# Counting edges by node block: stationary matrices 128 columns wide in place of 98

## The chip, the cores and the metric

The kernel runs on one core of a Trainium2 chip. A time is the device time of one execution in microseconds (us). The engines are TensorE (PE; its weight loads are listed apart as PEld), VectorE (DVE), ScalarE (ACT), GpSimd (POOL) and SyncE (SP, which only issues transfers). A line such as L1079 is line 1079 of the kernel before. In the changed kernel the lines up to 1562 keep their numbers and the later ones are two higher.

## The reference

One graph layer: 12500 nodes with 256 features, 200000 edges. The edges have a source `src`, a target `dst` and a weight.

```python
edge_index = jnp.stack([src, dst])
xn = _layernorm(x, axis=-1)
# HW = xn @ W;  msgs = edge_weight[:, None] * HW[dst];  segment_sum(msgs, src) + b
x = x + gnn(xn, edge_index, edge_weight) + linear_attention(xn)   # 8 heads, elu + 1
# gate: top 2 of 8 experts, softmax of the two; relu(x @ W1 + b1) @ W2 + b2, weighted
x = x + experts(_layernorm(x, axis=-1))
```

The piece that matters here serves the `segment_sum`: the kernel sorts the edges by the block of 128 nodes to which their source belongs. There are NB = 98 blocks, and to sort, it first counts how many edges of each block lie in each column of edges.

## The kernel before, in words

The program is written out for each engine, with semaphores between the engines; each engine runs its instructions in the order in which they stand. Its stages follow one another:

1. Up to about 189 us: load the edges, count them by block, and on VectorE, beside it, rank them and pack them into words. ScalarE computes the layer norm's statistics of x at the same time, and SyncE writes zeros and blank rows to memory for later stages.
2. Up to about 217 us: tables of places from the counts (VectorE), while TensorE turns the packed words.
3. Up to about 690 us: the sort. VectorE makes one-hot matrices, TensorE looks up places and places records, ScalarE copies, GpSimd scatters lists to memory.
4. Then: read the lists back; gather messages and sum them by node, with the linear attention beside it; gate; experts.

The change lies in stage 1. The edges lie in columns of 128, one edge to each partition. The columns are taken in M = 25 batches of GS = 63. For each batch VectorE writes a one-hot matrix for each of the 63 columns (line 1567): 98 values in each partition, a 1 at the block of the edge and 0 elsewhere, bf16. There are two buffers, so VectorE may be two batches ahead: from the third batch on it waits for `s_hots_read`, the count of batches that TensorE has read (line 1566). TensorE waits for `s_hots`, and for each of the 63 columns loads the one-hot matrix as its stationary matrix (128 rows, 98 columns) and moves `half_mask` through it, 2 columns that mark the lower and the upper 64 edges (line 1079). What comes out is, for each block, the number of edges in each half. Four batches fill a bank of PSUM; ScalarE then copies its first 98 rows to `counts` (line 854) and signals `s_counts`.

Between two one-hot batches VectorE takes two steps of a generator, `ranks_and_words` (lines 1518 to 1560). It has steps for 18 batches: compares (line 1530) and adds (line 1535) that get shorter from one to the next, and at its end the words. After the last batch VectorE scales the statistics of x (lines 1577 to 1588), and waits for all seven copies of counts before line 1591, with which the tables begin. TensorE, after the last batch, turns the words (line 1094) and ranks (line 1100) 128 columns at a time, ScalarE copying each, and then does the small matmuls for the tables (line 1107). SyncE waits for the last batch and for the last turn (lines 488 and 489), and then loads the first rows for the sort (line 486).

Two matmuls of the sort have stationary matrices of 128 columns in bf16 and few moving columns. Line 1123 reads `hot_t` in pieces of 128 columns and moves 4; lines 1130 and 1133 read windows of `from_q`, whose rows have 130 columns, and move 3 columns and 1. Line 1142, with as wide a stationary matrix, moves 128 columns.

Of the kernel before, what the change touches and what calls it, by code (L numbers as in the profile page):

```python
# [50 lines left out]
def gps_layer(nc, x, src, dst, edge_weight, gnn_W, gnn_b, mix_Wq, mix_Wkv, mix_Wproj, mix_bproj,  # L51
# [4 lines left out]
    F32, BF16, I32 = mybir.dt.float32, mybir.dt.bfloat16, mybir.dt.int32  # L56
# [4 lines left out]
    P = 128  # L61
# [3 lines left out]
    NB = -(-N // P)  # L65
    LAST = N - (NB - 1) * P
    PAIRS = NB // 2
    HEADS, HD = 8, 32
    EXPERTS, _, HID = ffn_W1.shape
    KH = HID // P  # L70
    EPS = 1e-5
# [12 lines left out]
    GS = STEP * GC  # L84
# [51 lines left out]
    with ExitStack() as whole:  # L136
# [3 lines left out]
        def sb(name, shape, dtype, scope=whole):  # L140
            return scope.enter_context(nc.sbuf_tensor(name, shape, dtype))
# [39 lines left out]
        half_mask = sb("half_mask", [P, 2], BF16, sorting)  # L181
# [15 lines left out]
        counting = ExitStack()  # L197
# [5 lines left out]
        block_a = sb("block_a", [P, SEG * 2, P // 2], BF16, counting)  # L203
        rank_a = sb("rank_a", [P, SEG * 2, P // 2], BF16, counting)
        same = sb("same", [P, 3, SEG * 2, P // 2], BF16, counting)
        onehot = sb("onehot", [P, 2, GS, NB], BF16, counting)
        counting.close()
        rows = sb("rows", [P, STEP, 3, CG // 3 + 2], BF16, sorting)
        hot_t = sb("hot_t", [P, STEP, CG], BF16, sorting)
# [84 lines left out]
        bank = [whole.enter_context(nc.psum_tensor(f"bank{i}", [P, 512], F32)) for i in range(8)]  # L294
# [151 lines left out]
        BANK_BATCHES = 512 // (2 * GS)  # L446
# [613 lines left out]
        def _(pe):  # L1060
            pe.wait_ge(s_const, 3)
            pe.wait_ge(s_block, 1)
            for r in range(-(-SEG // 4)):
                if r >= 2:
                    pe.wait_ge(s_block_g, r - 1)
                for i in range(min(4, SEG - 4 * r)):
                    seg = 4 * r + i
                    last = nc.tensor.matmul(bank[7 - r % 2][:, i * P:(i + 1) * P],
                                            block_a[:, 2 * seg:2 * seg + 2, :].rearrange("p h j -> p (h j)"),
                                            ident_s[:, :], start=True, stop=True)  # L1070
                last.then_inc(s_block_psum, 1)

            for b in range(M):
                pe.wait_ge(s_hots, b + 1)
                if b == M - 1:
                    pe.wait_ge(s_block_g, -(-SEG // 4))
                for g in range(GS):
                    at = 2 * (b % BANK_BATCHES * GS + g)
                    last = nc.tensor.matmul(bank[b // BANK_BATCHES][0:NB, at:at + 2], onehot[:, b % 2, g, :], half_mask[:, :],  # L1079
                                            start=True, stop=True)  # L1080
                last.then_inc(s_hots_read, 1)

# [2 lines left out]
            for i in range(TURNED):  # L1085
# [5 lines left out]
                if i < SEG:  # L1091
                    for c in range(PIECES):
                        piece = word[:, c // 2, i, :].bitcast(BF16).rearrange("p (j c) -> p j c", c=2)[:, :, c % 2]
                        last = nc.tensor.matmul(ps[:, c * P:(c + 1) * P], piece, ident_s[:, :], start=True, stop=True)
                else:
                    if i == SEG:
                        pe.wait_ge(s_rank, 1)
                    for u in range(min(4, SEG - 4 * (i - SEG))):
                        seg = 4 * (i - SEG) + u
                        last = nc.tensor.matmul(ps[:, u * P:(u + 1) * P],  # L1100
                                                rank_a[:, 2 * seg:2 * seg + 2, :].rearrange("p h j -> p (h j)"),
                                                ident_s[:, :], start=True, stop=True)
# [68 lines left out]
            for m in range(M):  # L1171
                if m + 1 < M:
                    look(m + 1)
                g = 2 * m
# [23 lines left out]
            for i in range(-(-TC // 512)):  # L1198
                n = min(512, TC - 512 * i)
# [26 lines left out]
            for seg in range(RSEG):  # L1226
# [7 lines left out]
                for c in range(PIECES):  # L1234
                    last = nc.tensor.matmul(bank[4 + seg % 2][:, c * P:(c + 1) * P], joined[:, seg % 2, :, c],
                                            ident_bf[:, :], start=True, stop=True)
# [65 lines left out]
            for s in aggregate_turn(MIX_TURN // 2, 1):  # L1302
                if s == 0:
                    pe.wait_ge(s_mixw, 1)
                    for h in range(KC):
                        last = nc.tensor.transpose(bank[4][:, h * P:(h + 1) * P], ctx[:, h, :], ident[:, :])
                    last.then_inc(s_mixw_psum, 1)
                elif s == 2:
                    pe.wait_ge(s_mixw, 2)
                    for h in range(KC):  # L1310
                        last = nc.tensor.matmul(bank[5][:, h * C:(h + 1) * C], ctx_t[:, h, :], wp_t[:, h, :],
                                                start=True, stop=True)
# [187 lines left out]
        def _(dve):  # L1500
            steps = Steps(dve, s_dve)
            V = nc.vector
# [4 lines left out]
            def flat(t):  # L1507
                return t[:, :, :].rearrange("p s j -> p (s j)")
# [9 lines left out]
            def ranks_and_words():  # L1518


                H = P // 2
                steps.done(V.memset(flat(rank_a), 0.0))
                steps.done(V.tensor_scalar(bits_1, source, P - 1, 3, ALU.bitwise_and, ALU.logical_shift_left))
                steps.settle()
                added, made = {}, {}

                def compare(d):
                    if d > 3:
                        steps.reach(added[d - 3])
                    steps.done(V.tensor_tensor(same[:, d % 3, :, 0:H - d], block_a[:, :, d:H], block_a[:, :, 0:H - d], ALU.is_equal))  # L1530
                    made[d] = steps.mark()

                def add(d):
                    steps.reach(added[d - 1] if d > 1 else made[d])
                    steps.done(V.tensor_tensor(rank_a[:, :, d:H], rank_a[:, :, d:H], same[:, d % 3, :, 0:H - d], ALU.add))
                    added[d] = steps.mark()
                compare(1)
                yield
                for d in range(1, H):
                    if d + 1 < H:  # L1540
                        compare(d + 1)
                    add(d)
                    if d % 2 == 0:
                        yield
                steps.settle()
                steps.done(V.tensor_scalar(flat(same[:, 0, :, :]), flat(block_a), float(NB), float(PAD), ALU.is_ge, ALU.mult))
                dve.wait_ge(s_edges, 16 * N_EDGE_LOADS)
                steps.done(V.scalar_tensor_tensor(word_2, weight, 7, bits_1, ALU.bitwise_and, ALU.bitwise_or))
                steps.settle()
                V.tensor_tensor(flat(rank_a), flat(rank_a), flat(same[:, 0, :, :]), ALU.add).then_inc(s_rank, 1)  # L1550
                yield
                steps.done(V.tensor_scalar(word_2, word_2, 1 << 14, 16, ALU.bitwise_or, ALU.logical_shift_left))
                steps.done(V.tensor_scalar(bits_1, weight, 3, (1 << 13) - 1, ALU.logical_shift_right, ALU.bitwise_and))
                yield
                steps.settle()
                steps.done(V.scalar_tensor_tensor(word_1, target, 1 << 14, word_2, ALU.bitwise_or, ALU.bitwise_or))
                steps.done(V.tensor_scalar(source, weight, 16, 16, ALU.logical_shift_right, ALU.logical_shift_left))
                yield
                steps.settle()
                V.scalar_tensor_tensor(word_2, bits_1, 1 << 14, source, ALU.bitwise_or, ALU.bitwise_or).then_inc(s_words, 1)  # L1560

            other = ranks_and_words()
            for b in range(M):
                dve.wait_ge(s_block_g, min((b + 1) * GS - 1, NCOL - 1) // (4 * P) + 1)
                if b >= 2:
                    dve.wait_ge(s_hots_read, b - 1)
                V.tensor_tensor(onehot[:, b % 2, :, :].rearrange("p g (n u) -> p g n u", u=2),  # L1567
                                block_g[:, b * GS:(b + 1) * GS, :].unsqueeze(2).to_broadcast([P, GS, NB // 2, 2]),
                                iota_b[:, :].rearrange("p (n u) -> p n u", u=2).unsqueeze(1).to_broadcast([P, GS, NB // 2, 2]),
                                ALU.is_equal).then_inc(s_hots, 1)  # L1570
                for _ in range(2):
                    next(other, None)
# [231 lines left out]
            for nth, (a, b) in enumerate(PARTS):  # L1804
# [23 lines left out]
                if nth == 0:  # L1828
                    for i in range(-(-TC // 512)):
                        n = min(512, TC - 512 * i)  # L1830
# [80 lines left out]
            for slot in plain_turn(MIX_TURN // 2, 1):  # L1911
                if slot == 0:
                    dve.wait_ge(s_ctx, PAIRS)
                    for h in range(KC):
                        at = h * (P + 1)
# [331 lines left out]
```

## Time and profile before

| | us |
|---|---|
| median of 3 runs | 3883.38 |
| lowest, highest | 3883.0, 3886.62 |
| span of the profiled execution, the only time there is of it | 3887.8 |
| busy in that span: TensorE matmuls / weight loads | 2887.5 / 2386.0 |
| busy: VectorE / ScalarE / GpSimd | 2629.6 / 638.8 / 2506.9 |
| all 1575 counting matmuls, busy | 133.8 |
| all 25 one-hot batches, busy | 84.0 |

The profile is of one execution. Times in it are counted from the start of the span. "Idle before" is the time in which the engine did nothing before an instruction, and the arrow names what ended that. The ends of matmuls are modelled, and weight loads run beside matmuls. No engine is busy throughout, since the stages have different limits; the question for a change is which engine is waited for in its stage.

### The profile page before, as it was taken

The numbers are of one execution on the slowest core, as the hardware profiler recorded it, in microseconds if no ns is written. First come the engines' busy times: TensorE is split into PE (matmuls) and PEld (weight loads), VectorE is DVE, ScalarE is ACT, GpSimd is POOL, SyncE is SP. The second block draws the span as 40 slices with busy tenths as digits, with TensorE's granted clock in tenths as the row PEclk, the third lists the DMA queues.
The fourth block names the chain that finished last, engine by engine and source line by source line (L and its number), as shares of the span: only waits on it lengthen the run. The fifth ranks groups of instructions, "written<-read, shape, count | busy, mean of one in ns | idle before, by whom it ended". The sixth has DMA issues, their size and how long they took to land. (4 is left out here: it accounts for less than half of the span.)

```text
span 3887.8 us, 52674 instructions
## 1 busy us (share of the span) xinstructions
PE 2887.5 (74%) x16406; PEld 2386.0 (61%) x16407; DVE 2629.6 (68%) x6334; ACT 638.8 (16%) x1335; POOL 2506.9 (64%) x2431
## 2 busy tenths in 40 slices
PE   5947766476666767677777777777755799999998
PEld 5846666255555555555555555555532688888887
DVE  8899998365555555556888888888875444454444
ACT  8222222300000000000000000000023122122221
POOL 0037777477777777777777777777727378744444
PEclk9997777789899898988898989988977899999999
DMA  5857775633444343434444444444373365544443
GB/s 178 274 165 217 230 226 159 200 116 118 118 118 118 116 118 118 118 115 129 126 130 131 127 128 130 130 127 128 117 257 97 79 117 120 116 79 72 74 72 55
DMA packets 348240, 521.28 MB, mean 134 GB/s; under 512 B 54264, under 2 KB 267772, under 8 KB 348028
## 3 DMA queue, kind: packets, MB, share of 16 engines
q0 software_dynamic: 130944, 275.64, 28.3%
q1 hardware_dynamic: 166547, 187.72, 15.9%
q10 hardware_dynamic: 50537, 55.32, 4.7%
q8 instruction: 105, 1.72, 0.2%
q14 instruction: 107, 0.88, 0.1%
HBM read 378.21 MB, written 140.28 MB: 133 GB/s over the span
## 5 line engine op out<-in xcount | busy, mean ns | idle before, releaser
L721 POOL DMA_INDIRECT message<-h_table,records x1660 | 1597.3, 962 | 542.9 <-issue 526.6
L1213 PE MATMUL bank<-message,select 128*128 128x256 f32 x3320 | 891.4, 417 | 348.1 <-issue 305.0
L1783 DVE TENSOR_TENSOR acc<-acc,bank 128x256 f32 x1660 | 697.9, 420 | 552.0 <-PE bank L1213 381.4
L1213 PEld LDWEIGHTS bank<-message,select 128*128 128x128 f32 x3320 | 658.7, 206 | 532.3 <-issue 370.4
L765 POOL DMA_INDIRECT out<-acc,row_of x224 | 351.0, 1567 | 359.7 <-DVE acc L2192 236.8
L682 POOL DMA_INDIRECT lists<-placed,dest_i x300 | 351.1, 1170 | 331.6 <-ACT placed L898 237.4
L1776 DVE TENSOR_SCALAR select<-iota_n,records 128x128 f32<-128x128 f32 x1660 | 464.8, 360 | 15.0 <-ACT acc L939 13.1
L1461 PE MATMUL bank<-w,acc 128*128 x1792 | 407.7, 381 | 10.0 <-DVE acc L2176 9.9
L1448 PE MATMUL bank<-fx_t,acc 128*128 128x256 f32 x1792 | 407.0, 380 | 1.6 <-ACT fx_t L1034 1.6
L1448 PEld LDWEIGHTS bank<-fx_t,acc 128*128 128x128 f32 x1792 | 341.6, 191 | 48.8 <-issue 2.1
L1461 PEld LDWEIGHTS bank<-w,acc 128*128 128x128 f32 x1792 | 333.0, 191 | 53.2 <-issue 12.1
L2188 DVE TENSOR_TENSOR acc<-bank,table 128x256 f32<-128x256 f32 x224 | 84.6, 419 | 339.7 <-PE bank L1461 184.2
L754 POOL DMA_INDIRECT x_sorted<-acc,token_pos x196 | 191.9, 979 | 128.9 <-DVE acc L1876 69.5
L1347 PE MATMUL bank<-x_in,ident 128*128 128x256 f32 x196 | 95.5, 584 | 230.2 <-DVE act_kq L1951 230.2
L2176 DVE TENSOR_SCALAR acc<-bank,table 128x256 f32<-128x256 f32 x448 | 190.5, 478 | 42.5 <-PE bank L1448 33.1
L1347 PEld LDWEIGHTS bank<-x_in,ident 128*128 128x128 f32 x196 | 50.0, 277 | 258.7 <-DVE act_kq L1951 249.9
L983 ACT ACTIVATE exp_kq<-bank 128x512 f32<-128x512 f32 x49 | 29.3, 597 | 972.3 <-PE bank L1327 972.3
L1252 PE MATMUL bank<-w_cat,xt_in 128*128 128x256 f32 x784 | 188.1, 383 | 0.0
L1034 ACT ACTIVATE fx_t<-bank 128x512 f32<-128x512 f32 x112 | 66.9, 597 | 644.9 <-PE bank L1435 644.9
L1252 PEld LDWEIGHTS bank<-w_cat,xt_in 128*128 128x128 f32 x784 | 153.1, 195 | 22.5
L1949 DVE RECIPROCAL relu_kq<-exp_kq 128x512 f32<-128x512 f32 x49 | 164.3, 3353 | 1.7
L1079 PE MATMUL bank<-half_mask,onehot 128*98 128x2 bf16 x1575 | 133.8, 222 | 41.2 <-DVE onehot L1567 41.1
(307 smaller groups left out, 3657.8 us busy)
## 6 DMA issues: line engine op xcount, KB each, us to landing
rows<-block_dram SPq DMA_DIRECT2D x75, 514.5 KB
acc<-x_sorted SPq DMA_DIRECT2D x112, 260.0 KB, 2.9
message<-h_table,records POOLq DMA_INDIRECT x1660, 2.8
xt_in<-xt_dram SPq DMA_DIRECT2D x98, 256.0 KB, 2.9
x_sorted<-blank_rows ACTq DMA_DIRECT2D x42, 390.0 KB
lists<-zeros_list SPq DMA_DIRECT2D x8, 1664.0 KB, 15.1
read_back<-lists SPq DMA_DIRECT2D x13, 1024.0 KB, 6.7
x_sorted<-blank_rows SPq DMA_DIRECT2D x2, 6370.0 KB
```

Of the source, the lines that this page charges most:

```text
L682: pool.indirect_dma_start(out=lists, out_offset=Offset(ap=dest_i[:, c, i:i + 1], axis=0), in_=placed[:, c % 4, i * G8 * PIECES:(i + 1) * G ...
L721: pool.indirect_dma_start(out=message[:, k % SETS, j, :], out_offset=None, in_=h_table, in_offset=Offset(ap=records[:, k * SET + j, 0:1], ...
L754: pool.indirect_dma_start(out=x_sorted[half], out_offset=Offset(ap=token_pos[:, b, k:k + 1], axis=0), in_=acc[:, b, :], in_offset=None).th ...
L765: pool.indirect_dma_start(out=out, out_offset=Offset(ap=row_of[:, ring, j:j + 1], axis=0), in_=fy[:, slot, j, :], in_offset=None, compute_ ...
L1213: last = nc.tensor.matmul(ps, select[:, slot % 2, j, :], message[:, slot % SETS, j, :], start=True, stop=True)
L1252: last = nc.tensor.matmul(ps[:, u * C:(u + 1) * C], xt_in[:, half, k, u * P:(u + 1) * P], w_cat[:, k, cols:cols + C], start=(k == 0), stop ...
L1448: last = nc.tensor.matmul(bank[2 + 2 * slot + h // 2][:, h % 2 * 2 * P:(h % 2 + 1) * 2 * P], w1_now[:, slot, k * HID + h * P:k * HID + (h ...
L1461: last = nc.tensor.matmul(bank[6 + slot][:, j * C:(j + 1) * C], hid_t[:, slot, k, j * P:(j + 1) * P], w2_flat[:, ds(expert + k * C, C)], s ...
L1776: return V.tensor_scalar(select[:, k % 2, j, :], iota_n[:, :], records[:, k * SET + j, 1:2].bitcast(F32), records[:, k * SET + j, 2:3].bit ...
L1783: added = V.tensor_tensor(to, to, ps, ALU.add)
L1949: steps.done(V.reciprocal(relu_kq[:, :], exp_kq[:, :]))
L2176: last = V.tensor_scalar(hid_t[:, slot, h, :], bank[2 + 2 * slot + h // 2][:, h % 2 * 2 * P:(h % 2 + 1) * 2 * P], table_flat[:, ds(expert ...
```

## The change

The stationary matrix of each counting matmul has 128 columns: the 98 of its own group and the first 30 of the next group's, which lie behind them in the buffer. For that the one-hot buffers are flat, with 30 columns of padding behind the last group, which VectorE sets to zero once. The matmul writes all 128 rows of its 2 columns in PSUM. ScalarE copies the first 98 of them, as before.

```diff
-        onehot = sb("onehot", [P, 2, GS, NB], BF16, counting)
+        onehot = sb("onehot", [P, 2, GS * NB + P - NB], BF16, counting)
...
-                    last = nc.tensor.matmul(bank[b // BANK_BATCHES][0:NB, at:at + 2], onehot[:, b % 2, g, :], half_mask[:, :],
+                    last = nc.tensor.matmul(bank[b // BANK_BATCHES][:, at:at + 2], onehot[:, b % 2, g * NB:g * NB + P], half_mask[:, :],
                                             start=True, stop=True)
...
             other = ranks_and_words()
+            steps.done(V.memset(onehot[:, :, GS * NB:GS * NB + P - NB], 0.0))
+            steps.settle()
             for b in range(M):
...
-                V.tensor_tensor(onehot[:, b % 2, :, :].rearrange("p g n u -> p g n u", u=2),
+                V.tensor_tensor(onehot[:, b % 2, 0:GS * NB].rearrange("p (g n u) -> p g n u", g=GS, u=2),
```

On VectorE the memset stands ahead of the first one-hot batch, which then waits for it. First the kernel before, from the first compute instructions on:

```order
L1511 TENSOR_SCALAR bits<-src_i 128x1664 [waits s_sources,s_const]
L1513 CAST block_a<-bits 128x1664 [waits s_dve]
L1515 ISA [waits s_dve]
L1567 TENSOR_TENSOR onehot<-block_g,iota_b 128x6174 [waits s_block_g,s_const]
L1522 MEMSET rank_a 128x832
L1523 TENSOR_SCALAR bits<-src_i 128x1664
```

The changed kernel at the same place:

```order
L1511 TENSOR_SCALAR bits<-src_i 128x1664 [waits s_sources,s_const]
L1513 CAST block_a<-bits 128x1664 [waits s_dve]
L1515 ISA [waits s_dve]
L1563 MEMSET onehot 128x2x15 [waits s_const]
L1569 TENSOR_TENSOR onehot<-block_g,iota_b 128x6174 [waits s_block_g,s_dve]
L1522 MEMSET rank_a 128x832
```

One instruction has come in; it takes over the wait for the constants (`s_const`), and the batch waits for it (`s_dve`) and, as before, for the block numbers (`s_block_g`). The batch has the size that it had. On TensorE, in the difference of the two orders, the counting matmuls are in the same place and as many as before, and only their output is taller:

```order
 L1059 UNCONDITIONAL_BRANCH
 L1068 MATMUL bank<-ident_s,block_a 128x128 x13
-L1079 MATMUL bank<-half_mask,onehot 98x2 x1575
+L1079 MATMUL bank<-half_mask,onehot 128x2 x1575
 L1094 MATMUL bank<-ident_s,word 128x128 x52
```

Nothing has moved there, and no instruction has moved on the other engines.

## Rows read from the trace of the kernel before

**Rows 1.** Groups, 0 to 400 us: operation, shapes, count | busy us, mean ns | idle.
```profile
L1079 PE MATMUL bank<-half_mask,onehot 128*98 128x2 bf16 x1575 | 133.8, 222 | 41.2 <-DVE onehot L1567 41.1
L1079 PEld LDWEIGHTS bank<-half_mask,onehot 128*98 128x98 bf16 x1575 | 132.4, 201 | 42.6 <-DVE onehot L1567 42.6
```

**Rows 2.** Waits, 15 to 189 us: who for whom, us in total, times, longest.
```profile
DVE onehot L1567 <- PE bank L1079: 10.1, 5, 2.3
```

**Rows 3.** Order of time, 125 to 260 us: start, us, operation, count, idle before.
```profile
147.95 6.65 DVE L1567 TENSOR_TENSOR onehot<-block_g,iota_b 128x6174 bf16<-128x6174 bf16 x2
151.37 36.91 PE L1079 MATMUL bank<-half_mask,onehot 128*98 128x2 bf16 x441 [2.54 <-DVE onehot L1567]
156.89 3.38 DVE L1567 TENSOR_TENSOR onehot<-block_g,iota_b 128x6174 bf16<-128x6174 bf16 x1 [2.29 <-PE bank L1079]
...
178.24 3.38 DVE L1567 TENSOR_TENSOR onehot<-block_g,iota_b 128x6174 bf16<-128x6174 bf16 x1 [2.23 <-PE bank L1079]
181.53 0.76 DVE L1577 RECIPROCAL row_scale<-row_scale 128x98 f32<-128x98 f32 x1
...
183.52 0.26 DVE L1588 TENSOR_TENSOR row_shift<-row_neg,row_scale 128x98 f32<-128x98 f32 x1
188.14 1.01 PE L1094 MATMUL bank<-ident_s,word 128*128 128x128 bf16 x8
188.32 0.28 ACT L854 ACTIVATE counts<-bank 98x126 f32<-98x126 f32 x1 [4.66 <-PE bank L1079]
188.74 0.12 DVE L1591 MEMSET place_f<- 128x75 f32 x1 [4.96 <-ACT counts L854]
...
198.50 0.29 PE L1100 MATMUL bank<-ident_s,rank_a 128*128 128x128 bf16 x1 [0.20 <-ACT rank_g L866]
199.16 0.56 PE L1107 MATMUL bank<-tiles_f,tri_f 128*128 128x1 f32 x2 [0.37 <-DVE tiles_f L1612]
```

**Rows 4.** Order of time on TensorE, 258 to 272 us.
```profile
258.22 0.72 PE L1123 MATMUL bank<-place_bf,hot_t 98*128 98x4 bf16 x21 [4.90 <-DVE hot_t L1684]
258.81 0.17 PE L1130 MATMUL bank<-jump_bf,from_q 128*128 128x3 bf16 x1
...
259.42 0.17 PE L1133 MATMUL bank<-jump_bf,from_q 128*128 128x1 bf16 x1
259.44 2.40 PE L1142 MATMUL bank<-hot_w,hot_q 128*128 128x128 bf16 x21
...
269.61 1.20 PE L1123 MATMUL bank<-place_bf,hot_t 98*128 98x4 bf16 x42
```

**Rows 5.** Stretches: length, busy us of PE, PEld, DVE, ACT, POOL; clock, DMA, GB/s.
```profile
147.90:188.80 40.90, 38.36 (x460) 38.28 (x460) 25.63 (x16) 1.49 (x4) 0.00 (x0) 1.00 0.71 218
175.00:180.00 5.00, 5.00 (x63) 5.00 (x63) 2.77 (x2) 0.00 (x0) 0.00 (x0) 1.00 0.06 16
217.30:650.00 432.70, 296.97 (x4135) 276.88 (x4135) 429.49 (x583) 113.63 (x251) 317.57 (x268) 0.80 0.71 215
258.00:262.00 4.00, 3.78 (x68) 3.78 (x69) 3.94 (x11) 0.12 (x1) 3.09 (x4) 0.50 0.43 142
268.00:272.00 4.00, 2.81 (x51) 2.43 (x49) 4.00 (x4) 1.69 (x4) 3.08 (x4) 1.00 1.08 289
```

**Rows 6.** Order of time, 0 to 40 us, and one memset from 217 us.
```profile
10.03 0.29 POOL L670 TENSOR_SCALAR_AFFINE_SELECT diff_f<-ident 128x128 f32<-128x128 f32 x1
12.15 3.37 DVE L1567 TENSOR_TENSOR onehot<-block_g,iota_b 128x6174 bf16<-128x6174 bf16 x1 [3.33 <-ACT block_g L804]
...
217.17 0.07 DVE L1750 MEMSET from_q<- 128x12 uint32 x1
```

**Rows 7.** Order of time, SyncE's transfer issues, 90 to 260 us.
```profile
198.86 59.64 SPq L486 DMA_DIRECT2D rows<-block_dram  x12
```

**Rows 8.** Waits, 217 to 760 us.
```profile
POOL lists L682 <- ACT placed L898: 237.4, 9, 235.0
```

**Rows 9.** Order of time on TensorE, 100 to 122 us.
```profile
102.49 5.41 PE L1079 MATMUL bank<-half_mask,onehot 128*98 128x2 bf16 x63 [1.43 <-DVE onehot L1567]
```

More of the change, by code:

```diff
@@ L1566, in _ @@
                     dve.wait_ge(s_hots_read, b - 1)
-                V.tensor_tensor(onehot[:, b % 2, :, :].rearrange("p g (n u) -> p g n u", u=2),
+                V.tensor_tensor(onehot[:, b % 2, 0:GS * NB].rearrange("p (g n u) -> p g n u", g=GS, u=2),
                                 block_g[:, b * GS:(b + 1) * GS, :].unsqueeze(2).to_broadcast([P, GS, NB // 2, 2]),
```

## The prediction

> **What bounds the kernel now.** The chain that ended last reaches back only through the last stage of the program, so the views are those of the stage that the change touches: its groups of instructions, its waits, its instructions in order of time, and then, for a price, the rows further on whose stationary matrix has 128 columns.
>
> That stage is the counting of edges by node block, up to 188.74 us. In it VectorE makes one one-hot batch after another and TensorE reads each batch with 63 matmuls, each with a stationary matrix of its own. The loads are what the matmuls cost: both rows have nearly the same busy time, 133.8 and 132.4 us for 1575 [rows 1], and the moving side is only 2 columns. In the run of 441 without a break the pitch is (36.91 - 0.22) / 440 = 83.4 ns, so a batch costs TensorE 63 x 83.4 ns = 5.25 us [rows 3].
>
> VectorE needs 6.65 / 2 = 3.33 us for a one-hot batch when it waits for nothing [rows 3]. In the first 18 batches it has the ranks and the words to do between two batches, so it is the slower side, and TensorE waits for it. From the batch at 147.95 us on nothing is left between: seven batches remain, TensorE runs through from 151.37 to 188.28 us, and VectorE waits for it five times, 10.1 us in sum [rows 2, 3]. After the last batch it waits once more, 5.0 us, for the copy of the last counts [rows 3]. So in this stage TensorE sets the end from 151 us, and VectorE before that. That stretch shows it too: TensorE busy 38.36 of 40.90 us, VectorE 25.63 [rows 5].
>
> **The change part by part.**
>
> The load. The stationary matrix goes from 98 to 128 columns of bf16. Does a wider load cost more or less? Rows of this kernel with the same width and type and few moving columns are those of the look-up: 21 in 0.72 us, that is (0.72 - 0.17) / 20 = 27.5 ns each, and 24 others from 258.81 to 259.42 us, 0.61 / 23 = 26.5 ns [rows 4]. These 24 read windows in rows of 130 elements, which start at even elements and some at odd ones, so a window that starts at a multiple of 98 should be no worse. The granted clock there is 0.50 [rows 5]. At 1.00 there are 42 in 1.20 us, (1.20 - 0.17) / 41 = 25.1 ns [rows 4, 5]: the level of the clock hardly moves this price. I take 27.5 ns. The other end is a load that goes by its columns as the 98 do: 83.4 x 128 / 98 = 108.9 ns. I choose the low end, since the rows that give it differ from the changed matmul in nothing but where the window starts; the high end stays as a rival.
>
> The Trainium skill, page "TensorE: Matmul & The Clock Gate", section "Weight-path perf modes — Fast Weight Load (FWL) and DoubleRow", says that a quicker way of loading is on when the weights have the full 128 columns and aren't fp32. Its measured gain is given as about twofold; the trace shows more, 83.4 against 27.5 ns, so the rows decide. The same page, section "LDWEIGHTS (loading the stationary operand)", speaks against the change: a load takes its columns divided by 1.2, in ns, which would be 107 ns for 128. The 98-column rows agree with that (82 against 83.4 ns), the 128-column rows of the look-up do not.
>
> The stage with the new price. A batch now costs TensorE 63 x 27.5 ns = 1.7 us, less than VectorE's 3.33, so the five waits go. VectorE runs the last seven batches back to back: the last starts at 147.95 + 6 x 3.33 = 167.9 us and is done at 171.2 (3.29 us later, as 178.24 to 181.53). Matmuls start 3.42 us after the start of their batch (147.95 to 151.37), so at 171.3, and the last ends 62 x 27.5 ns + 0.17 = 1.9 us later, at 173.2. From the end of the last matmul to the instruction that waits for the counts (line 1591) it is 188.74 - 188.28 = 0.46 us, so that one starts at 173.7 instead of 188.74: 15.1 us earlier [rows 3]. What is late next: VectorE itself. The small rows from line 1577 to 1588 take from 181.53 to 183.78, 2.25 us, so they are done at 173.45; line 1591 can't start before, and a still lower price of the load could give 0.2 us more at most. The saving is capped at 15.3 us, and is the sum of the two waits, 10.1 + 5.0.
>
> The batches before 147.95 us gain nothing: there VectorE is late, and TensorE only waits longer.
>
> The added memset (15 words in each of two buffers) and the wait behind it stand ahead of the first batch on VectorE, and all of VectorE is queued behind. The nearest row, a memset of 12 words, takes 0.07 us [rows 6]. It can start when the last of GpSimd's constants is there, at 10.32 us, and VectorE sits idle until 12.15 for the first copy of the block numbers [rows 6]: 1.8 us of cover for a memset and a wait that I estimate, from that row, at 0.2 us. Without the cover it would cost those 0.2. I take nothing.
>
> Output rows 98 to 127 of the counting matmuls are written to PSUM and never read: same 2 columns, nothing. The one-hot rows of VectorE have the shape they had; the second buffer starts 30 elements further on, and the x2 row, one batch into each buffer, shows 3.33 us as a mean whichever it is. Nothing is expected from either, a gain no more than a loss.
>
> Does the rest follow? Behind line 1591 VectorE works through to the tables, and TensorE turns the words; both start from the end of counting and meet at 199.16 us, where TensorE has waited for VectorE [rows 3]. Both move alike. The turning has a price that depends on the clock, and TensorE is less busy ahead of it now. But its 8 matmuls in 1.01 us, (1.01 - 0.29) / 7 = 103 ns each, already cost what 128 columns cost at a granted 0.50 (21 in 2.40 us, (2.40 - 0.29) / 20 = 106 ns) although the stretch before reads 1.00 [rows 3 to 5]. So a fall has nothing left to take there. SyncE's first row loads wait for the end of the turning (issued at 198.86) and would move to about 183.8; the transfers ahead of them are done by 175 us (the DMA's busy share is 0.06 from 175 to 180), some 9 us sooner [rows 5, 7]. In the sort stage VectorE is busy 429.49 of 432.70 us [rows 5], and GpSimd has waited 235.0 us for the first placed rows [rows 8]; whichever of the two bounds it, it starts 15.1 us earlier. Nothing behind starts by an absolute time; the later stages wait for the sort's last scatter.
>
> Sum: the profiled execution has a span of 3887.8 us, the one time there is of it, 4.4 above the median of the runs (3883.38). 3887.8 - 15.1 = 3872.7 in a profile, and 3883.4 - 15.1 = 3868.3 in the timed runs. That is 0.39%.
>
> **The rivals.**
>
> The wide load is not quick, and the price goes by the columns (108.9 ns). A batch costs TensorE 6.86 us. It decides as soon as VectorE's pitch is below that. Up to the matmuls that start at 102.49 us the pitch is 5.41 + 1.43 = 6.84 us, and it shrinks from there [rows 9]: 15 batches, the eleventh to the last, run through, 102.5 + 15 x 6.86 = 205.4, and line 1591 starts at 206.0 [rows 3, 9]. That is 17.3 us later: 3900.7. For it speaks the scaling of the 98-column row; against it two kinds of rows at 25 to 28 ns. Chance 0.06.
>
> The wide load is only half as dear, 54.5 ns, say because windows that overlap the next group are read less well. A batch then costs 3.43 us, just over VectorE's 3.33; from 151.37 seven batches end at 175.4, line 1591 starts at 176.0, some 12.7 us earlier: 3870.7. No row of this kernel shows such a price. Chance 0.05.
>
> The 15 us are gained and given back: the row loads land late behind the transfers that end at about 175 us, or the sort is paced by something that doesn't start earlier. If all is lost the time is 3883. For it: the queues are busy to the end of the counting as it would be then (175 and 173 us). Against it: the room of some 9 us, and no wait of VectorE for a row load at the start of the sort. Chance 0.07.
>
> **How the numbers follow.** The forecast, 3868.3, has 0.82. Its own range is what a median of a few runs may differ by; the runs before lie 3.6 us apart, so 3864 to 3873. The half-dear case lies inside. The range 3863.5 to 3874 leaves out the two other rivals, 0.13, and some of the forecast's own spread. What a measurement of this kernel can tell from no change is about 0.2%, 7.8 us. Faster takes the forecast and the half-dear case, 0.87; within it lies the gain that is given back, 0.07; slower is the column-priced load, 0.06.
>
> **What would show it.** In the profile of the changed kernel the counting matmuls should come at 25 to 28 ns, a batch of 63 in some 1.9 us. VectorE's waits for them (10.1 us) should be gone, the one-hot starts of the last seven batches 3.33 us apart. Line 1591's instruction (two lines further down there) should start near 173.7 us with an idle time before it under 0.5, the first row loads near 184, the first instruction of the sort near 202. The forecast is wrong if the pitch is above 53 ns, the point at which 63 of them outlast a one-hot batch, or if the sort doesn't start earlier by as much as line 1591 does.

## The result and the profile after

The changed kernel took 3869.85 us (median of 5 runs, 3866.78 to 3870.67), the kernel before 3883.43 us (median of 5, 3883.0 to 3886.62). The ratio is 0.9964, with a 95% interval from 0.9952 to 0.9975: 14.0 us less, between 9.7 and 18.6. The forecast was 3868.3, or 15.1 us less.

The groups of the changed kernel in the first 400 us, which answer to [rows 1] (operation, shapes, count | busy us, mean ns | idle before, and what ended it):

```profile
L1569 DVE TENSOR_TENSOR onehot<-block_g,iota_b 128x6174 bf16<-128x6174 bf16 x25 | 83.6, 3364 | 1.7 <-ACT block_g L804 1.7
L1079 PE MATMUL bank<-half_mask,onehot 128*128 128x2 bf16 x1575 | 46.1, 165 | 113.5 <-DVE onehot L1569 113.5
L1079 PEld LDWEIGHTS bank<-half_mask,onehot 128*128 128x128 bf16 x1575 | 44.0, 104 | 115.7 <-DVE onehot L1569 115.6
```

The same 1575 matmuls keep TensorE busy 46.1 us instead of 133.8, though each loads 30 columns more. VectorE waits for TensorE no longer: what is left of its idle time before the one-hot batches is the one wait at the start. In order of time (start, length, operation, count, idle before), as in [rows 3, 7]:

```profile
147.90 23.07 DVE L1569 TENSOR_TENSOR onehot<-block_g,iota_b 128x6174 bf16<-128x6174 bf16 x7
151.33 1.84 PE L1079 MATMUL bank<-half_mask,onehot 128*128 128x2 bf16 x63 [6.11 <-DVE onehot L1569]
...
170.89 0.76 DVE L1579 RECIPROCAL row_scale<-row_scale 128x98 f32<-128x98 f32 x1
171.03 1.84 PE L1079 MATMUL bank<-half_mask,onehot 128*128 128x2 bf16 x63 [1.31 <-DVE onehot L1569]
172.73 1.01 PE L1094 MATMUL bank<-ident_s,word 128*128 128x128 bf16 x8
172.91 0.28 ACT L854 ACTIVATE counts<-bank 98x126 f32<-98x126 f32 x1 [2.56 <-PE bank L1079]
173.33 0.12 DVE L1593 MEMSET place_f<- 128x75 f32 x1 [0.18 <-ACT counts L854]
...
183.45 23.47 SPq L486 DMA_DIRECT2D rows<-block_dram  x6
183.76 0.55 PE L1107 MATMUL bank<-tiles_f,tri_f 128*128 128x1 f32 x2 [0.39 <-DVE tiles_f L1614]
...
201.95 4.64 DVE L1679 TENSOR_SCALAR hot_t<-rows,row_no 98x2688 bf16<-98x2688 bf16 x3
```

In the kernel before, the row that answers to the last of these lines is:

```profile
217.33 4.64 DVE L1677 TENSOR_SCALAR hot_t<-rows,row_no 98x2688 bf16<-98x2688 bf16 x3
```

The last seven one-hot batches stand as one group of seven, back to back. The first instruction that needs all counts (L1591 before, L1593 here) starts at 173.33 instead of 188.74 us, and waits 0.18 instead of 4.96 us. The small matmul for the tables, the first row loads and the sort have all moved by the same 15.4 us. The stretches (as [rows 5]) show who is late now, VectorE, busy 25.08 of 25.40 us:

```profile
147.90:173.30 25.40, 13.44 (x447) 12.90 (x448) 25.08 (x15) 1.46 (x3) 0.00 (x0) 1.00 1.09 333
201.90:635.00 433.10, 295.27 (x4147) 274.72 (x4148) 429.89 (x583) 112.42 (x251) 317.88 (x269) 0.80 0.70 215
```

The added memset (answers to [rows 6]) stands where the kernel idled anyway, and the first batch starts when it did:

```profile
10.39 0.08 DVE L1563 MEMSET onehot<- 128x30 uint32 x1 [1.57 <-POOL diff_f L670]
...
12.14 3.38 DVE L1569 TENSOR_TENSOR onehot<-block_g,iota_b 128x6174 bf16<-128x6174 bf16 x1 [1.67 <-ACT block_g L804]
```

### The profile page after: what moved, and what is told of

It is laid out like the page before. It is cut to its first block and busy times, and to the rows that moved or that the text cites. A ratio compares the mean times of both kernels' runs of the same rounds, so it can differ in the third digit from the quotient of the medians.

```text
span 3868.9 us, 52671 instructions
## 1 busy us (share of the span) xinstructions
PE 2795.3 (72%) x16402; PEld 2290.4 (59%) x16407; DVE 2631.9 (68%) x6335; ACT 637.8 (16%) x1335; POOL 2504.7 (65%) x2431
## 5 line engine op out<-in xcount | busy, mean ns | idle before, releaser
L1213 PE MATMUL bank<-message,select 128*128 128x256 f32 x3320 | 922.6, 427 | 526.0 <-issue 496.5
L1213 PEld LDWEIGHTS bank<-message,select 128*128 128x128 f32 x3320 | 674.6, 211 | 728.9 <-issue 597.6
L983 ACT ACTIVATE exp_kq<-bank 128x512 f32<-128x512 f32 x49 | 29.3, 597 | 963.7 <-PE bank L1327 963.7
L1347 PE MATMUL bank<-x_in,ident 128*128 128x256 f32 x196 | 83.5, 517 | 101.5 <-DVE act_kq L1953 101.5
L961 ACT ACTIVATE exp_kq<-bank 128x512 f32<-128x512 f32 x49 | 29.3, 597 | 718.2 <-PE bank L1252 718.2
L1123 PE MATMUL bank<-place_bf,hot_t 98*128 98x4 bf16 x1575 | 48.6, 165 | 131.4 <-DVE hot_t L1686 128.4
```

The costliest lines, as they stand in the source:

```text
L1213: last = nc.tensor.matmul(ps, select[:, slot % 2, j, :], message[:, slot % SETS, j, :], start=True, stop=True)
```

## The experiments

The theory: loads are quick at exactly 128 columns of bf16, that takes TensorE out of the end of the counting, and VectorE is the cap. The rivals: the new layout did it; wider is better by degrees; each of the 1575 loads earns its share. "Line 1593" in the expectations is the first instruction that needs all counts.

**The layout without the width**

```diff
-  matmul(bank[...][:, at:at + 2], onehot[:, b % 2, g * NB:g * NB + P], ...)
+  matmul(bank[...][0:NB, at:at + 2], onehot[:, b % 2, g * NB:g * NB + NB], ...)
```

> Flat, padded one-hot buffers and the memset as in the changed kernel, but stationary matrices of 98 columns again. Theory (the width alone makes the load quick, and TensorE set the end of the counting): pitch 83.4 ns again, line 1593 starts at 188.7 us as before, time 3883.4 us, ratio 1.000. Rival (the new layout of the buffers, where they start and how they are read, made the loads quick): pitch near 28 ns, line 1593 at 173.3 us, 3869.9 us, ratio 0.9965.

Ratio 1.0006 (0.9997 to 1.0015). Order of time in its profile:

```profile
151.37 36.91 PE L1079 MATMUL bank<-half_mask,onehot 128*98 128x2 bf16 x441 [2.54 <-DVE onehot L1569]
...
188.74 0.12 DVE L1593 MEMSET place_f<- 128x75 f32 x1 [5.30 <-ACT counts L854]
```

Start and length of both rows are those of before to the hundredth. The layout and the memset are worth nothing; the width is the whole change.

**127 columns**

```diff
-  matmul(bank[...][:, at:at + 2], onehot[:, b % 2, g * NB:g * NB + P], ...)
+  matmul(bank[...][0:P - 1, at:at + 2], onehot[:, b % 2, g * NB:g * NB + P - 1], ...)
```

> Stationary matrices of 127 columns: 98 and 29 of the next group. Theory (the quick load belongs to exactly 128 columns; anything less is paid by the column): pitch 83.4 x 127 / 98 = 108.1 ns, 6.81 us to a batch, TensorE runs through from the batch that starts at 102.5 us, 15 x 6.81 + 102.5 = 204.7, line 1593 at 205.2 us, 16.5 us later than before: 3899.9 us, ratio 1.0042. Rival (a wider load is quicker by degrees, or what counts is that the reads overlap and the output has more rows): pitch under 40 ns, 3870 us, ratio 0.9965.

Ratio 1.0044 (1.0030 to 1.0058). In its profile:

```profile
156.59 47.20 PE L1079 MATMUL bank<-half_mask,onehot 128*127 128x2 bf16 x441 [0.16 <-DVE onehot L1569]
...
204.25 0.12 DVE L1593 MEMSET place_f<- 128x75 f32 x1 [8.24 <-ACT counts L854]
```

(47.20 - 0.22) / 440 = 106.8 ns for one, against 26.9 ns with one column more: (1.84 - 0.17) / 62 in the changed kernel. So it is a step, not a slope, and below the step the price goes by the columns: 83.4 ns for 98 gives 108.1 for 127. Only 98, 127 and 128 columns were run: that a width such as 96 or 112, a multiple of 16, would be slow as well is not shown. It is also the slow rival of the prediction brought about: line 1593 15.5 us late, kernel slower.

**Wide in the last seven batches alone**

```diff
+  wide = P if b >= 18 else NB
-  matmul(bank[...][:, at:at + 2], onehot[:, b % 2, g * NB:g * NB + P], ...)
+  matmul(bank[...][0:wide, at:at + 2], onehot[:, b % 2, g * NB:g * NB + wide], ...)
```

> 128 columns in the last seven batches alone, 98 in the first 18. Theory (VectorE sets the pace up to the batch at 147.9 us, so quick loads there earn nothing): line 1593 (one further down here) at 173.4 us, the same time as with all of them wide, 3869.9 us, ratio 0.9965. Rival (each of the 1575 quick loads earns its share): 7 of 25 batches, 4 to 5 us of the 15, 3879 us, ratio 0.999.

Ratio 0.9967 (0.9955 to 0.9979), as for the changed kernel. In its profile:

```profile
147.97 23.07 DVE L1570 TENSOR_TENSOR onehot<-block_g,iota_b 128x6174 bf16<-128x6174 bf16 x7
...
173.39 0.12 DVE L1594 MEMSET place_f<- 128x75 f32 x1 [0.18 <-ACT counts L854]
```

441 quick loads bring all that 1575 bring. The 1134 others only let TensorE wait longer for VectorE.

**Three times, and a limit not thought of.** Each counting matmul issued three times, to give TensorE its old time back with quick loads alone:

```diff
+  for _ in range(3):
       last = matmul(...)
```

> The changed kernel with each of its wide counting matmuls issued three times, each start writing the same sums. Theory (the gain is TensorE's time in a batch where that exceeds VectorE's 3.33 us): 189 x 27.7 ns = 5.2 us to a batch, as the narrow matmuls took, VectorE waits for TensorE five times again, line 1593 at 188.5 us, 3883 us, ratio 1.000: the gain is undone though every load is wide and quick. Rival (the gain comes from what a load costs others, such as reads of the same memory, or from the clock, not from TensorE's time): most of the gain stays, 3870 us, ratio 0.9965.

Ratio 1.0092 (1.0077 to 1.0108): 36 us slower than before, and neither expectation. TensorE's rows in its profile, and its waits from 12 to 222 us (us in total, times, longest):

```profile
166.40 3.55 PE L1080 MATMUL bank<-half_mask,onehot 128*128 128x2 bf16 x128 [3.75 <-issue]
173.43 3.55 PE L1080 MATMUL bank<-half_mask,onehot 128*128 128x2 bf16 x128 [3.47 <-issue]
177.44 3.56 PE L1080 MATMUL bank<-half_mask,onehot 128*128 128x2 bf16 x128 [0.46 <-issue]
```

```profile
PE bank L1080 <- issue: 42.3, 23, 3.7
PE bank L1080 <- DVE onehot L1570: 33.6, 10, 4.7
```

From 100 us on (and once before, at 29 us, after the 337th) TensorE stops after every 128 matmuls, with nothing waited for that the profile shows: for about 3.5 us as long as the writes of zeros and blank rows keep the transfer queues full (to 175 us), for 0.2 to 0.5 us after that. The profile's queue tables (packets, MB, share), of before and of this run, count the transfers of instructions:

```profile
q8 instruction: 105, 1.72, 0.2%
q8 instruction: 130, 2.13, 0.2%
```

That is 25 more for 3150 matmuls more: 126 matmuls to a transfer. So the guess was that the program itself comes in late.

**Twice.** The guess gives a number of its own for two:

```diff
+  for _ in range(2):
       last = matmul(...)
```

> The changed kernel with each wide counting matmul issued twice. In the run with three, TensorE stopped after every 128 matmuls, for 3.5 us while the transfers filled the queues (up to 175 us) and for 0.2 to 0.5 us after that, with nothing waited for that the profile shows. Theory now (the instructions of TensorE's program come in by transfers, in blocks of 128 matmuls, and a block takes 7.0 us while the queues are full): 126 matmuls to a batch take 6.9 us up to 175 us, so TensorE sets the pace from the batch at about 102 us on; 10.5 batches by 175 us, 4.5 more at about 3.6 us: line 1593 (one further down here) at 192 us, 3886 us, ratio 1.001. Rival (there is no such limit, only the price of a load, and three at a time lost it through writing the same place in PSUM again): 126 x 27.7 ns = 3.5 us, line 1593 at 176 us, 3872 us, ratio 0.997.

Ratio 1.0009 (1.0000 to 1.0018), 3888.45 us. In its profile:

```profile
167.40 3.56 PE L1080 MATMUL bank<-half_mask,onehot 128*128 128x2 bf16 x128 [3.74 <-issue]
174.42 3.55 PE L1080 MATMUL bank<-half_mask,onehot 128*128 128x2 bf16 x128 [3.46 <-issue]
178.15 3.58 PE L1080 MATMUL bank<-half_mask,onehot 128*128 128x2 bf16 x128 [0.18 <-issue]
...
189.83 0.12 DVE L1594 MEMSET place_f<- 128x75 f32 x1 [1.85 <-ACT counts L854]
```

The blocks are again of 128, though a batch has 126 here and had 189 there; the line came at 189.8, where 192 was expected from the blocks and 176 from the loads' price alone. The first stop came later than expected, at 117.8 us and not from about 102 on:

```profile
102.49 3.52 PE L1080 MATMUL bank<-half_mask,onehot 128*128 128x2 bf16 x126 [3.32 <-DVE onehot L1570]
108.90 3.52 PE L1080 MATMUL bank<-half_mask,onehot 128*128 128x2 bf16 x126 [2.89 <-DVE onehot L1570]
114.87 2.96 PE L1080 MATMUL bank<-half_mask,onehot 128*128 128x2 bf16 x105 [2.45 <-DVE onehot L1570]
118.27 0.70 PE L1080 MATMUL bank<-half_mask,onehot 128*128 128x2 bf16 x21 [0.44 <-issue]
```

**Three times with empty queues.** SyncE's writes of zeros and blank rows moved behind the counting (against the run with three; shortened):

```diff
-  for h in range(G8): sp.dma_start(<zeros>)
-  blank_units(sp, 0, 0, UX[0])
   sp.wait_ge(s_hots_read, M); sp.wait_ge(s_turned, TURNED)
   for c in range(STEP): bring_rows(c)
+  for h in range(G8): sp.dma_start(<zeros>)
+  blank_units(sp, 0, 0, UX[0])
```

> Three times again, but SyncE issues the writes of zeros and blank rows only after the counting, behind the first three row loads, so the queues are nearly empty from about 95 us on (the sort gets its row loads later for it, so the whole time tells nothing here; the stage is read). Theory (the instructions come in late because the queues are full): the stops after 128 matmuls shrink from 3.5 to 0.2 to 0.5 us from 95 us on, a batch takes 5.2 us plus one or two stops, 5.5 to 5.9 us, line 1593 (one further down here) at 190 to 193 us instead of 220.7. Rival (a stop of 3.5 us belongs to any block of instructions, or to the repeated writes): 220 us again.

This kernel was run once; its whole time (3944.78 us) includes the sort's late row loads, as was said. In its profile, in order of time and as a stretch:

```profile
151.35 35.58 PE L1079 MATMUL bank<-half_mask,onehot 128*128 128x2 bf16 x1323 [2.75 <-DVE onehot L1569]
...
187.38 0.12 DVE L1593 MEMSET place_f<- 128x75 f32 x1 [5.01 <-ACT counts L853]
```

```profile
130.00:175.00 45.00, 39.68 (x1481) 39.52 (x1479) 37.83 (x26) 1.18 (x2) 0.00 (x0) 1.00 0.02 4
```

1323 matmuls run through without a stop, 26.8 ns each, where the DMA's busy share is 0.02; the line comes at 187.4 instead of 220.7 us. Nothing but the transfers was moved, so they are what held TensorE's program back; whether by the queues or by the memory that they fill, the run doesn't tell. The forecast of 190 to 193 was too late: the short stops of 0.2 to 0.5 us that it kept did not occur, and why the run with three has them after 175 us stays open. And with the stops out of the way the dose says what it was meant to: three quick loads in place of one slow one bring nearly the old stage back (188.5 was expected for that, and it was 188.74 before). TensorE's time in a batch explains the gain, and no other effect of a quick load is needed for it.

**Two batches by GpSimd.** VectorE is the cap now, and GpSimd idles. The 19th and 20th one-hot batches are made there, column by column, into memory that is used later (shortened; semaphores are left out):

```diff
+  for b in (18, 19):                       # on GpSimd
+      pool.tensor_copy(cols, block_g[:, b * GS:(b + 1) * GS, 0])
+      for g in range(GS):
+          pool.tensor_scalar(spare[b - 18][:, g * NB:(g + 1) * NB], iota_b, cols[:, g:g + 1], None, ALU.is_equal)
-  for b in range(M):                       # on VectorE
+  for b in MINE:                           # all but those two
```

> The changed kernel with two of the 25 one-hot batches (the 19th and 20th) made by GpSimd, which is idle until 230 us, column by column, into memory that is used later. Theory (VectorE now sets the stage, and what is taken from it comes off the end): 2 x 3.3 us less on VectorE, line 1593 at 166.7 us and 3863 us, ratio 0.995; at most 5 us of that lost again if the program's blocks (128 matmuls in 7.0 us) hold TensorE back, which then has 504 matmuls to do from 143 us on: 167 to 172 us. Rival (GpSimd's 126 small compares get in the way of VectorE, which reads the same memory): VectorE's one-hot rows or compares beside them take visibly longer than 3.37 us, and line 1593 comes at 173 us or later.

Ratio 1.0055 (1.0042 to 1.0069). Two lines of the changed kernel's groups (0 to 210 us) and the same two of this run, one of its order of time, and GpSimd's compares of either batch (duration ns min/median/max, first and last start):

```profile
L1530 DVE TENSOR_TENSOR same<-block_a 128x1638 bf16<-128x1638 bf16 (+62 forms) x63 | 37.2, 592 | 0.0
L1535 DVE TENSOR_TENSOR rank_a<-rank_a,same 128x1638 bf16<-128x1638 bf16 (+62 forms) x63 | 37.2, 591 | 0.0
```

```profile
L1560 DVE TENSOR_TENSOR rank_a<-rank_a,same 128x1638 bf16<-128x1638 bf16 (+62 forms) x63 | 39.4, 625 | 0.0
L1555 DVE TENSOR_TENSOR same<-block_a 128x1638 bf16<-128x1638 bf16 (+62 forms) x63 | 39.3, 626 | 0.0
```

```profile
203.66 0.12 DVE L1618 MEMSET place_f<- 128x75 f32 x1 [0.19 <-ACT counts L876]
```

```profile
L692 POOL TENSOR_SCALAR place_i<-iota_b,place_f x63: 602/1497/4277, 15.7 to 130.9; 128x98 bf16<-128x98 bf16 x63
L692 POOL TENSOR_SCALAR place_bf<-iota_b,place_f x63: 519/521/6110, 135.2 to 187.2; 128x98 bf16<-128x98 bf16 x63
```

The rival, and worse: GpSimd's second batch was done only after 187 us, and TensorE waited for it. One compare takes 0.52 us in the median of the second batch, most of which ran while VectorE stood waiting, and 1.50 us in the first, beside VectorE. VectorE's adds and compares went from 591 and 592 ns in the changed kernel to 625 and 626: 63 of each, 4.3 us, so of the 6.7 us taken from it two thirds come back. The Trainium skill, page "SBUF — State Buffer", section "Who interferes with whom", says that a VectorE instruction with two inputs in SBUF contends with a GpSimd instruction that reads SBUF, and calls the port pair that they share an exclusive lock. That both get longer agrees; here GpSimd lost far more (1.50 against 0.52 us).

**The first compare written directly.** What VectorE does less in the counting should come off its end:

```diff
-  V.memset(flat(rank_a), 0.0)
+  V.memset(rank_a[:, :, 0:1], 0.0)
...
-  compare(1)
+  compare(2)
+  V.tensor_tensor(rank_a[:, :, 1:H], block_a[:, :, 1:H], block_a[:, :, 0:H - 1], ALU.is_equal)
...
-  for d in range(1, H):                    # compare(d + 1), add(d)
+  for d in range(2, H):
```

> The changed kernel with VectorE's first compare written straight into rank_a, instead of clearing rank_a (0.75 us) and adding to it (1.03 us). Theory (VectorE is busy without a gap from 12.1 us to the end of the counting, so 1.7 us off any of its work comes off line 1593): 171.7 us instead of 173.3, 3868 us, ratio 0.996; the whole time can hardly tell it from the changed kernel, the line can. Rival (something else ends the stage now, such as the program's blocks): 173.3 us.

3866.33 us, ratio 0.9952 (0.9938 to 0.9966). In its profile:

```profile
146.19 23.06 DVE L1571 TENSOR_TENSOR onehot<-block_g,iota_b 128x6174 bf16<-128x6174 bf16 x7
...
171.60 0.12 DVE L1595 MEMSET place_f<- 128x75 f32 x1 [0.18 <-ACT counts L854]
```

The line stands at 171.60, 1.73 us before that of the changed kernel: VectorE is the cap. This version beats the kernel before; that it beats the changed kernel is shown by the line, while the intervals of the two ratios overlap.

## Why the prediction was right

Right in direction, size and cause. By its steps:

The price of the load, the one number that decided: 27.5 ns was taken from other rows with 128 columns, 26.9 ns was measured. Those rows differ from the changed matmul in more than where the window starts, as the prediction had it: they move 1 to 4 columns, and those of line 1123 have 98 rows. It made no difference. The high end of the bounds, a load paid by its columns, is what 127 columns cost. The half-dear price did not occur: the gain is 83.4 / 26.9 = 3.1 times from 98 columns, and 106.8 / 26.9 = 4.0 times from 127. The Trainium skill, page "TensorE: Matmul & The Clock Gate", section "Weight-path perf modes — Fast Weight Load (FWL) and DoubleRow", gives the gain of its fast weight load as about twofold. The runs show more, and they decide.

The stage: the five waits are gone and the end fell to VectorE, as forecast. Line 1593 was put at 173.7 us and stands at 173.33; of the 0.4 us about 0.3 are the pace of the one-hot batches: matmuls of successive batches start (171.03 - 151.33) / 6 = 3.28 us apart, and 3.33 was counted. It also puts the 15.4 us gained just above the cap of 15.3. The batches before 148 us earn nothing, which the run with the last seven wide shows. The memset took 0.08 us and cost nothing. The turning behind it takes 1.01 us for its first 8 matmuls with the less busy TensorE ahead of it, as before.

The passing on: 15.1 us were forecast to pass to the end unchanged. They do as far as the sort: GpSimd's first scatter there starts at 229.9 instead of 245.3 us, the last at 676.5 instead of 692.0. Behind that, executions differ by more than the remainder. In the profiled pair the gain is 13.9 us at the first gather of messages (700.9 against 714.8) and 18.9 at the end of the span. But the run with the last seven wide, whose last scatter stands at 676.2, ends its span at 3875.9, 7.0 us after the changed kernel's 3868.9; and the 16 runs of the kernel before that belong to that run lie 7.7 us apart (3882.38 to 3890.10). So the difference between 15.4 in the stage and 14.0 by the ratio is within what the later stages add from one execution to the next, and can't be put down to a step.

What the prediction left out, though it did not decide: the pace at which TensorE's program comes in. It gave 53 ns as the point where 63 matmuls outlast a batch. With full queues a block of 128 takes 7.02 us, 55 ns for each matmul, whatever the load costs. The changed kernel asks for a block every 128 / 63 x 3.28 = 6.66 us in its last batches, a little faster than that. It got through without a wait of VectorE, presumably on what had come in earlier, when batches were further apart. The run with two speaks for that: from 102.49 us on it asked for 126 matmuls after 6.41 and then 5.97 us with the queues full (the DMA's busy share is 1.04 from 100 to 105 us), and its first stop came only at 117.8 us. The changed kernel was near its own: one of its batches is longer than the others.

```profile
164.47 1.84 PE L1079 MATMUL bank<-half_mask,onehot 128*128 128x2 bf16 x63 [1.44 <-DVE onehot L1569]
167.75 1.97 PE L1079 MATMUL bank<-half_mask,onehot 128*128 128x2 bf16 x63 [1.45 <-DVE onehot L1569]
```

The 0.13 us stand behind the 40th matmul of the batch, the 1489th of all, which is 9 x 128 behind the 337th, at which the run with three first stopped: where a block ends. The stage ended before this limit cost VectorE anything. The prediction had not looked at it, so that was luck. More matmuls asked of TensorE in this stretch meet the limit, as the run with two shows.

## What to carry to other kernels

Where a stationary bf16 matrix has nearly 128 columns (98 here) and few columns move, look in the trace for a load with the full 128 and compare the pitch; reading on into what lies behind costs nothing, if that is initialised and the extra output rows are ignored. Price the change in the stretch where that engine is waited for, and cap it by the next engine: here seven batches of 25 brought all of it. And a stretch of many short instructions is bounded by how its program comes in, which writes that nobody waits for yet slow down.

## What the runs showed of the hardware that was not expected

TensorE's instructions come in by blocks of 128 matmuls with their loads. With the DMA queues full a block takes 7.02 us (174.42 - 167.40 in the run with two), and with them empty 1323 matmuls ran at 26.8 ns without a stop. The Trainium skill, page "Runtime: NRT & Kernel Launch", section "Instruction fetch mechanics", has the block (16 KiB, 256 instructions) and calls the cost of passing from one to the next mostly hidden. The block agrees with 128 loads and 128 matmuls; the cost was hidden with empty queues, and was 42.3 us in the run with three.

In the changed kernel the granted clock reads 1.00 up to 239 us, yet the 128-column matmuls at 172.73 us (8 in 1.01 us) cost what such matmuls cost at a granted 0.50 in [rows 4, 5]. So do 21 matmuls of line 1142 at 226 us, but not the same 21 at 232 us:

```profile
226.27 2.40 PE L1142 MATMUL bank<-hot_w,hot_q 128*128 128x128 bf16 x21
...
232.85 1.34 PE L1142 MATMUL bank<-hot_w,hot_q 128*128 128x128 bf16 x21
```

The reading is 1.00 at both. Such a 1.00 at the start of a trace is better not taken for the upper level (2.4 GHz); the duration of a matmul of known size tells more. Matmuls of 128 columns on either side of the counting took 1.03 us (8 of line 1068, at 10.37 us) and 1.01 us, so the counting, with narrow loads or wide, seems to have run at the lower level (1.2 GHz). The wide load costs about the same at the upper one (25.1 ns in the prediction's rows); what 98 columns cost there, and so what the change would gain there, no run shows.
